# Reordering two norms on GpSimd and VectorE between the layers of a transformer kernel

## The diff under test

GpSimd fills `v_blk` after the two norms of the first half, where it had done so ahead of all norms; and it computes the first half's second factor ahead of the second half's first one. VectorE does the first half's sums and statistics ahead of the second half's residual sum, and applies the first half's second norm ahead of the second half's sums. The arithmetic, the tiles and the order on TensorE and ScalarE stay as they were.

```diff
--- before.py
+++ after.py
@@ -458,12 +458,13 @@
                         parts_of(n)
 
 
-            vb = v_blk.rearrange("p (n c) -> p n c", c=32)
-            pool.wait_ge(p0_free, NU)
-            link(pool.memset(v_blk[:], 0.0))
-            pool.memset(vb[0:KSEG, :, DH:DH + 1], 1.0).then_inc(blk_set, 1)
-            pool.memset(vb[KSEG:P, :, 16 + DH:16 + DH + 1], 1.0).then_inc(blk_set, 1)
-            pool.wait_ge(blk_set, 2)
+            def value_blocks():
+                vb = v_blk.rearrange("p (n c) -> p n c", c=32)
+                pool.wait_ge(p0_free, NU)
+                link(pool.memset(v_blk[:], 0.0))
+                pool.memset(vb[0:KSEG, :, DH:DH + 1], 1.0).then_inc(blk_set, 1)
+                pool.memset(vb[KSEG:P, :, 16 + DH:16 + DH + 1], 1.0).then_inc(blk_set, 1)
+                pool.wait_ge(blk_set, 2)
 
             def norm1(f):
                 pool.wait_ge(sq_set, f + 1)
@@ -476,8 +477,9 @@
                 pool.tensor_tensor(rstd2[:, f], ve2[:, f], half[:, 0:QUAD], ALU.pow).then_inc(root2, 1)
 
             norm1(0)
+            norm2(0)
+            value_blocks()
             norm1(1)
-            norm2(0)
             norm2(1)
             for f in range(NQ):
                 k_all = slice(f * HP * KN2, (f + 1) * HP * KN2)
@@ -1326,11 +1328,11 @@
             z_sum(0)
             heads0(0, 1)
             heads0(1, 1)
-            z_sum(1)
             v_sums(0)
             v_stats(0)
+            z_sum(1)
+            norm2(0)
             v_sums(1)
-            norm2(0)
             v_stats(1)
             norm2(1)
             split(0)
```

## The program it belongs to

```python
x = _layernorm(x + L0_attn(x))       # 16 heads, 4 key heads, ALiBi, softmax
x = _layernorm(x + L0_ffn(x))        # real(ifft(fft(x) @ w)) + bias: one 128x128 matrix
x = _layernorm(x + L1_attn(x))       # segments of 128 rows, every second key, 16 heads
x = _layernorm(x + L1_ffn(x))        # 16 experts: weighted q, k, v, attention, weighted output
```

## Where the time went without the edit

| | |
|---|---|
| median of three runs | 368.24 us |
| the profiled execution's own time | 370.13 us |
| its span, slowest core (core 5); all cores | 368.3 us; 360.7 to 368.3 us |
| busy share on core 5: TensorE, VectorE, ScalarE, GpSimd | 88%, 73%, 56%, 25% |
| granted clock, mean: core 5, core 7 | 0.908, 0.944 |
| granted clock, 216 to 221 us: core 5, core 7 | 0.50, 0.69 |
| granted clock, 221 to 226 us: core 5, core 7 | 0.50, 0.50 |
| granted clock, 260 to 295 us: core 5, core 7 | 0.80, 0.85 |
| granted clock, 295 to 325 us: core 5, core 7 | 1.00, 1.00 |

### Its profile

How to read it: one execution, slowest core, us unless ns; L and a number is a source line. 1 busy time by engine, 2 the same in 40 slices (tenths; PEclk the granted TensorE clock), 3 DMA queues, 4 the chain that set the end, 5 groups by cost and what they waited for, 6 DMA issues and landing times.

```text
span 368.3 us, 7011 instructions; the slowest of 8 cores (360.7 to 368.3 us)
## 1 busy us (share of the span) xinstructions
PE 324.0 (88%) x2716; PEld 191.6 (52%) x2716; DVE 269.7 (73%) x439; ACT 206.9 (56%) x433; POOL 90.5 (25%) x142
## 2 busy tenths in 40 slices
PE   8997999999999999999999963659859799999790
PEld 5474333333333333333344532337648799999580
DVE  1864799999999999999971144566556788888755
ACT  2747688888888888888878501403512223323320
POOL 1613004444433330000000114400025033453003
PEclk9989699999999999999999965855995799999986
DMA  6690000000000000000000410590000000000000
GB/s 171 149 313 31 0 4 3 1 4 4 2 2 2 3 1 3 2 3 3 3 0 3 96 20 0 142 201 8 4 0 3 0 0 2 2 1 3 0 0 16
DMA packets 7864, 11.07 MB, mean 30 GB/s; under 512 B 1555, under 2 KB 6675, under 8 KB 7318
## 3 DMA queue, kind: packets, MB, share of 16 engines
q1 hardware_dynamic: 7296, 9.20, 9.9%
q0 software_dynamic: 384, 1.05, 1.2%
q10 hardware_dynamic: 150, 0.36, 0.3%
HBM read 7.14 MB, written 0.13 MB: 20 GB/s over the span
## 4 chain that ended last, share of the span: by engine, by line
PE 69%; DVE 11%; DMA 7%; ACT 4%; issue 3%; SPq 2%; POOL 2%; POOLq 0%; DVEq 0%; ACTq 0%
PE ps_lo L656 17%; PE ps_lo L644 15%; PE ps_hi L622 7%; DMA q<-mrow 3%; PE ps_hi L932 3%; PE ps_hi L934 3%; PE ps_hi L933 3%; DMA w<-w_in 2%; PE ps_lo L932 2%; PE ps_lo L934 2%; PE ps_lo L933 2%; ACT probs L1109 2%; PE ps_hi L821 1%; PE ps_hi L999 1%; DMA k_rep<-qk_p 1%
## 5 line engine op out<-in xcount | busy, mean ns | idle before, releaser
L1256 DVE TENSOR_REDUCE mx<-ps_hi 128x2 f32<-128x1024 f32 x128 | 155.1, 1225 | 19.6 <-PE ps_hi L622 18.0
L1109 ACT ACTIVATE probs<-ps_lo 128x512 f32<-128x512 f32 x256 | 138.9, 599 | 27.9 <-PE ps_lo L644 21.8
L656 PE MATMUL ps_lo<-probs,v_all 128*32 128x256 f32 x1024 | 82.9, 396 | 1.9
L644 PE MATMUL ps_lo<-q,k 64*128 64x512 f32 x256 | 68.0, 501 | 1.9 <-ACT q L1048 1.0
L644 PEld LDWEIGHTS ps_lo<-q,k 64*128 64x128 f32 x256 | 26.3, 185 | 54.4 <-ACT probs L1109 41.6
L622 PE MATMUL ps_hi<-k,q 64*128 64x512 f32 x256 | 53.8, 410 | 0.2 <-DVE mx L1256 0.2
L656 PEld LDWEIGHTS ps_lo<-probs,v_all 128*32 128x32 f32 x1024 | 20.8, 108 | 48.4 <-ACT probs L1109 44.0
L1452 DVE SCALAR_TENSOR_TENSOR tok<-ps_hi,w_rt,tok 128x256 f32<-128x256 f32 (+1 forms) x64 | 29.1, 510 | 6.3 <-PE ps_hi L934 5.6
L451 POOL TENSOR_SCALAR mx_parts<-mx_whole 128x8 fp32r<-128x8 f32 x16 | 3.7, 233 | 120.4 <-issue 61.3
L622 PEld LDWEIGHTS ps_hi<-k,q 64*128 64x128 f32 x256 | 25.6, 191 | 3.2 <-ACT q L1048 1.1
L932 PE MATMUL ps_hi<-w_hi,op_hi 128*128 128x256 f32 (+1 forms) x84 | 25.8, 307 | 0.0
(11 more groups left out here) (275 smaller groups left out, 448.9 us busy)
## 6 DMA issues: line engine op xcount, KB each, us to landing
w_raw<-w_exp SPq DMA_DIRECT2D x4, 1024.0 KB, 11.7
q_rep<-qk_p SPq DMA_DIRECT2D x12, 128.0 KB, 4.7
k_rep<-qk_p POOLq DMA_DIRECT2D x8, 128.0 KB, 4.3
x0T<-x_t SPq DMA_DIRECT2D x2, 256.0 KB, 4.2
q<-mrow SPq DMA_DIRECT2D x32, 4.0 KB
q_rep<-seg_rows SPq DMA_DIRECT2D x2, 256.0 KB, 4.6
k_rep<-seg_rows SPq DMA_DIRECT2D x2, 256.0 KB, 5.1
k_rep<-qk_p SPq DMA_DIRECT2D x4, 128.0 KB, 4.6
```

The costliest lines, as they stand in the source:

```text
L644: pe.matmul(score0_bank(n, s), k0[rows, k_at:k_at + P], q0[rows, q_at:q_at + QN], start=True, stop=True, tile_position=(s * BAND, 0)).then ...
L656: mm = pe.matmul(o_bank()[32 * r:32 * r + 32, 0:OW], v_all[:, at:at + 32], probs[:, n % P_RING, r * OW:(r + 1) * OW], start=(kb == 0), sto ...
L1109: act.activation(probs[:, n % P_RING, a * QN:(a + 1) * QN], score0_bank(n, a), ACT.Exp).then_inc(s0_free, 1)
L1256: dve.reduce_max(mx0[:, j % 2, c, :, i], max0_banks(m).rearrange("p (h n) -> p h n", h=2), AX_X).then_inc(max0_done, 1)
```

## Measured

New time over old: 0.9846, so faster.

The change made the kernel faster: 362.5 us median of four runs (361.89 to 364.13), against 368.08 us (367.81 to 369.81) before. The ratio is 0.9846, with a 95% interval of 0.9801 to 0.9891. On a second chip, beside the kernel before, it was 361.79 against 367.91 us, ratio 0.9851 (0.9825 to 0.9876). The profiled execution after took 364.13 us. In some executions, whatever the kernel, the cores of one die ran slower throughout; the medians count all runs, the ratios leave these out.

A forecast was written before the change was run, and what follows sets the result against it. The prediction saw a serial chain of TensorE, ScalarE, GpSimd and VectorE; of 5.1 us idle time removed, the queue behind the second half's norm passes 4.4: 368.24 - 4.4 = 363.8 us, range 362.0 to 365.8.

The forecast's parts named there:

- the one forecast: VectorE's queue: taking the first half's second norm out from behind the second half's sums, which started at 223.29 us.
- The idle time ahead of the first half's transpose: TensorE, idle 5.09 us until 225.79 us: the transpose can follow at 220.7, 5.1 us earlier.
- The residual sum was not to be pushed back: VectorE: the first half's sums would end near 215.6 us, ahead of the second half's residual sum, ending just before 216.78.
- The first half's norm was to be done near 218.4 us: Sums, statistics, root and norm take about 5.2 us; norm done while TensorE still multiplies, block of values filled afterwards, off the path.
- The first half's split was to gain 4.4 us: VectorE: split queues behind the second half's norm, which moves from 229.57 to about 228.4 us; split starts there, before 232.80.
- the shift of the rest: Second half's transpose gains about as much as the split's 4.4 us; DMA transfers and all that follows shift with them.
- the forecast 4.4: Gain in us of the first half's split, taken off the whole time: 368.24 - 4.4 = 363.8 us.
- all was to shift alike: All that follows the splits and DMA transfers should shift with them, by 4.4 us, to the kernel's end.
- the forecast's strongest way to a slower kernel: TensorE's clock: shorter idle time shifts where it falls; expert products at half speed give 370.8 us; chance of slower 0.03.
- The price: 14 us of expert products, at granted clock 1.00 from 295 to 325 us, at half speed: 7 us more.

## Afterwards

### Why the prediction was right, and what it mis-sized

The main cause is the one forecast: the first half's second norm no longer waits behind the second half's first norm, neither on GpSimd nor on VectorE, and what follows from it starts sooner. Put ahead on both engines, with GpSimd's fill and the residual sum left where they were, it made the kernel 2.1 us faster (ratio 0.9942). With VectorE's new order alone the kernel was 1.2 us slower (1.0032), as VectorE stood at the norm for 5.97 us until GpSimd had made the other half's factor first. With GpSimd's alone it was 2.5 us slower (1.0067), as the late fill held back the second half's first factor, and VectorE waited 5.19 us for it ahead of the first half's norm.

The second share is the early start of the first half's sums, ahead of the second half's residual sum. With it, and the fill still ahead of all norms, the gain was 3.9 us (0.9894); without it, and the fill behind the first half's norms, only 1.3 us (0.9966). The early start without the passing was not run. The whole change gained 5.6 us (0.9846; 0.9851 on a second chip). Of the 1.7 us between 3.9 and 5.6 the traces explain 0.3 by the place of the fill; the rest stays open, and the intervals overlap.

The forecast was 363.8 us, a gain of 4.4, and 362.5 us was measured, inside its range. Step by step, on the slowest core of each profile, counted from the last copy of the first attention's heads:

- The idle time ahead of the first half's transpose was to vanish, 5.1 us. The two cores agree within 0.1 us in the end of the products before it; the transpose started 5.40 us earlier, and the idle time was gone.
- The residual sum was not to be pushed back. It moved by 0.1 us where TensorE had the full clock, and on the slowest cores not at all.
- The first half's norm was to be done near 218.4 us, and the fill to come after it, off the path. The fill began together with the norm, and four instructions that take 1.11 us alone took 2.37 beside it: the norm ended at 219.62. There it cost nothing, as TensorE was busy until 220.6; on cores with the full clock in the products before, it moved the transpose by 0.9 us (9.91 against 9.03 us after the heads, with the fill put first), which the next wait hid.
- The first half's split was to gain 4.4 us, as it queues behind the second half's norm. It gained 4.54.
- The step that was off was the shift of the rest: the second half was to gain about as much, and the DMA transfers to move along with the split. The second half's transpose gained 4.13 us, but its split only 2.57, as TensorE ran that half's queries and keys at half the clock, where it had the full clock before. The first half had the opposite: its queries and keys ran at the full clock, so ScalarE's copy of them came 7.07 us earlier, against 5.40 for the transpose. Its last transfer was issued 5.18 us earlier and took 2.74 us in place of 4.55, so it landed 6.99 us earlier; before, it ran beside the second half's transfers, issued from 237.78 us on, and now these are issued only 0.66 us ahead of its end. So the last wait before the first maxima of the second attention changed hands, from the transfers to VectorE's split of the second half. The maxima gained 4.97 us, near the forecast 4.4, but by another path: that is in part luck.
- Behind the first maxima all was to shift alike. The slowest core's end gained a further 1.0 us (5.97). The traces place it, in stretches of the same work: the maxima took 0.72 us less (granted clock 0.58 before, 0.62 after), the products for the experts' queries, keys and values 1.26 us more (0.82 and 0.78 in their first 23 to 24 us), and the attention behind them 1.50 us less (13.85 us at 0.88, 12.35 at 1.00). No run shows that the new order brings these about, so they are counted as luck of the clock on two cores.

The clock was the forecast's strongest way to a slower kernel, 7 us in the expert products. On the slowest cores these products lost only 1.26 us (58.09 us before, 59.35 after). The price was also worked out too low: 14 us of work at the full clock would take about 12 us more at half of it, an estimate from the keys and queries here, 2.04 and 1.91 us in place of 1.10 and 1.02; 7 us more is what 14 us spent at half the clock cost.

How the two halves changed places is seen on TensorE. Timeline before, core 5: the first half's keys and queries, the second half's transpose, its keys and queries.

```profile
227.96 2.04 PE L710 MATMUL ps_hi<-xs,wk 128*128 128x256 f32 x4 [1.05 <-ACT xs L1026]
...
229.80 1.91 PE L712 MATMUL ps_hi<-zT,w 128*128 128x512 f32 x2
...
232.53 0.66 PE L675 MATMUL ps_lo<-ident_sb,xa 128*128 128x128 f32 x4
...
234.47 1.10 PE L710 MATMUL ps_lo<-xs,wk 128*128 128x256 f32 x4 [1.28 <-ACT xs L1026]
...
235.41 1.02 PE L712 MATMUL ps_lo<-zT,w 128*128 128x512 f32 x2
```

After, core 7, the first half's took 1.10 and 1.02 us and the second half's 2.04 and 1.91, with 3.14 us of idle time ahead of the second half's transpose. The granted clock by stretch, core 7 of the changed kernel (us; busy time and instructions of each engine, clock, DMA share and GB/s):

```profile
222.50:225.50 3.00, 2.58 (x22) 1.60 (x22) 2.21 (x11) 0.86 (x1) 0.69 (x1) 1.00 0.00 0
230.00:234.90 4.90, 4.80 (x22) 2.78 (x22) 1.50 (x2) 1.02 (x1) 0.53 (x1) 0.50 0.70 175
```

The first half's products run at 2.4 GHz, the second half's, after the pause and a transpose at 2.4 GHz, at 1.2 GHz. On all eight cores the second half's keys took 1.10 us before and 1.95 to 2.05 after. The Trainium skill, "TensorE: Matmul & The Clock Gate", section "HAM oscillation — how this bites in real kernels", tells of waits, there for DMA, that send TensorE back to half the clock again and again. This trace agrees on the order of events, with a wait for VectorE (0.50 after 3.14 us idle). But the length of that wait does not decide it: on five of the eight cores of the same profile the wait was 0.76 to 0.92 us, and the second half's keys took 1.95 to 2.04 us as well. Timeline, core 0:

```profile
225.79 0.66 PE L677 MATMUL ps_lo<-ident_sb,xa 128*128 128x128 f32 x4 [0.81 <-DVE xa L1310]
...
227.50 2.04 PE L712 MATMUL ps_lo<-xs,wk 128*128 128x256 f32 x4 [1.05 <-ACT xs L1028]
```

What makes the clock fall there stays open. Its cost on the slowest core is the 1.56 us between the 4.13 that the second half's transpose gained and the 2.57 of its split.

### What to carry to other kernels

Where two engines hand a chain to each other in program order, move the urgent step ahead on both: either order alone made this kernel slower. Then ask which wait ends last after the move, since a gain at one step is passed on only as far as the next queue lets it; here the last wait went from a transfer to the other half's work. Filler work on GpSimd cost little here where it fell into a gap, but look at what VectorE does beside it, and at what waits on GpSimd behind it: with the sums late, the same late fill left 1.3 us of the gain.

### What was not expected of the hardware

VectorE's four `tensor_scalar` instructions on SBUF tensors, 128x128 float32 each, took 1.11 us alone and 2.37 beside a 128x2048 memset on GpSimd that began 0.08 us before them (core 7 of the changed kernel; 2.37 or 2.38 on all its cores). They did not run slowly throughout: the first started at 217.25 and ended at 219.05, just after the memset's end at 218.97, the second ended at 219.12, and the other two then took the usual 0.33 to 0.34 us. The memset itself took 1.80 us, as it did without them (1.81). The Trainium skill, "SBUF — State Buffer", section "Who interferes with whom", says that GpSimd and VectorE share a pair of SBUF ports as an exclusive lock, which an instruction of this kind can need, and that the second to come blocks until the first is done. The trace agrees with a block, not a slower rate: the first two instructions ended right behind the memset, and the others took their usual time.
